# Attention scores s1 spread over the partitions by two DMAs through DRAM in place of matmuls and a copy

## The diff under test

The scores s1 are taken from the projection by a small ScalarE copy (`s1c`, 128x8), written to a row of DRAM by one DMA and read back into all 128 partitions by a second, into one of two halves of `s1bc`, both issued by SyncE. The order of the 1024 nodes in `s1bc` is now that of the nodes in DRAM, so the sign instructions read it with a permuted access pattern (a step of 8 elements). The stores of the output, on the same engine's queue, alternate with the DMAs of the last layer. The matmuls with `w1rep`, their weights and the copy from PSUM go, and one PSUM bank comes free.

```diff
--- before.py
+++ after.py
@@ -84,12 +84,10 @@
         wnat = [sb(f"wnat{g}", [D, D]) for g in range(2)]
         wtr = [sb(f"wtr{g}", [D, D]) for g in range(2)]
         acol = [sb(f"acol{g}", [D, 2]) for g in range(2)]
-        arep = [sb(f"arep{g}", [D, P]) for g in range(2)]
 
         wext = [sb(f"wext{g}", [P, 2 * G]) for g in range(2)]
         wconv = sb("wconv", [P, 4 * D])
         wstack = [sb(f"wstack{g}", [P, D]) for g in range(2)]
-        w1rep = [sb(f"w1rep{g}", [P, P]) for g in range(2)]
 
         lnsum = sb("lnsum", [P, T])
         cent = sb("cent", [P, T, D])
@@ -100,7 +98,9 @@
         h = sb("h", [P, 2, T, D])
         hT = sb("hT", [P, T // 2, P])
         hp = sb("hp", [P, 2, T, G + 2])
-        s1bc = sb("s1bc", [P, N])
+        s1c = sb("s1c", [P, 2, T])
+        s1bc = sb("s1bc", [P, 2, N])
+        s1_rows = nc.dram_tensor("s1_rows", [2, N], F32).ap()
         hc = sb("hc", [P, 2, T, 2 * D])
         ab = sb("ab", [P, T, D])
         soft = sb("soft", [P, 2, T, D])
@@ -147,7 +147,7 @@
         oc, osq = em1, en
 
         acc = ps("acc", [P, CH, 512])
-        tp = ps("tp", [P, 2, 512])
+        tp = ps("tp", [P, 512])
         pj = ps("pj", [P, 2, 512])
         MEANS = P
         MAXIMA = P + D
@@ -156,9 +156,9 @@
         def mask_bank(t):
             return acc[:, t % CH].bitcast(BF16).rearrange("p (j i) -> p j i", i=P)
 
-        names = """x_in0 x_in1 x_in2 w_in row_in const_g ident_g identb_g rows_ps rows_sb wt_ps wt_sb arep_sb wa_ps wa_sb
+        names = """x_in0 x_in1 x_in2 w_in row_in const_g ident_g identb_g rows_ps rows_sb wt_ps wt_sb wa_ps wa_sb
             mask_nat mask_tr maskT_dve maskT_act acc_free deg_ps deg_sb deg1_sb base_sb base2_sb
-            ln_sum ln_cent ln_sq ln_ss ln_var ln_rstd h_done tr_done hT_done pj_done s1_done hp_done s1bc_done hc_done
+            ln_sum ln_cent ln_sq ln_ss ln_var ln_rstd h_done tr_done hT_done pj_done s1c_done s1row_done hp_done s1bc_done hc_done
             ab_done e1_done ln1_done feat_done sc1_done sc_done
             smx_done mxt_done mcol_done diag_done mbc_done hm_done z08_done pre_done ex_done
             vq_done below_done c_done miss_done scm_done ee_done chE_done topcopy_done top_done rest_done low_done main_done
@@ -239,9 +239,26 @@
                 sync.dma_start(wconv[q, o + D:o + 2 * D], w_in["L1_gnn_W_neigh"]).then_inc(S["row_in"], 16)
             sync.dma_start(xs[:, 2:B], xv[:, 2:B]).then_inc(S["x_in2"], 16)
             ov = out.rearrange("b (p t) d -> p b (t d)", t=T)
-            for b in range(B):
+
+            def spread_s1(a):
+                n, par = att_item(*a), a[1] % 2
+                sync.wait_ge(S["s1c_done"], n)
+                sync.dma_start(s1_rows[par].rearrange("(p t) -> p t", t=T), s1c[:, par]).then_inc(S["s1row_done"], 16)
+                sync.wait_ge(S["s1row_done"], 16 * n)
+                sync.dma_start(s1bc[:, par], s1_rows[par:par + 1].to_broadcast([P, N])).then_inc(S["s1bc_done"], 16)
+
+            def store(b):
                 sync.wait_ge(S["x_done"], item(ATT3, b))
                 sync.dma_start(ov[:, b:b + 1], xs[:, b:b + 1]).then_inc(S["out_done"], 16)
+
+            for b in range(B):
+                spread_s1((ATT0, b))
+            for b in range(B):
+                if b >= 3:
+                    store(b - 3)
+                spread_s1((ATT3, b))
+            for b in range(B - 3, B):
+                store(b)
             sync.wait_ge(S["out_done"], 16 * B)
         W_IN, ROW_IN = 16 * 6, 16 * 12
 
@@ -632,9 +649,6 @@
 
 
             for g in range(2):
-                dve.wait_ge(S["w_in"], W_IN)
-                v.tensor_copy(arep[g][:], acol[g][:, 0:1].to_broadcast([D, P])).then_inc(S["arep_sb"], 1)
-            for g in range(2):
                 dve.wait_ge(S["wt_ps"], g + 1)
                 v.tensor_copy(wtr[g][:], acc[0:D, g, 0:D]).then_inc(S["wt_sb"], 1)
             dve.wait_ge(S["const_g"], 1)
@@ -646,7 +660,6 @@
                 for half in range(2):
                     q, o = slice(half * D, half * D + D), half * G
                     v.tensor_copy(wext[g][q, o:o + 2], acc[0:D, g, 128:130])
-                    v.tensor_copy(w1rep[g][q], acc[0:D, g, 256:256 + P])
                     v.tensor_copy(wstack[g][q], wnat[g][:] if g == 0 else wtr[g][:])
                     last = v.tensor_copy(wext[g][q, o + 2:o + G], wnat[g][:] if g == 0 else wtr[g][:])
                 last.then_inc(S["wa_sb"], 1)
@@ -725,25 +738,21 @@
             def hT_A(a, par):
                 if a and a[0] != CHAN:
                     act.wait_ge(S["tr_done"], tr_item(*a))
-                    s.activation(hT[:].rearrange("p k n -> p (k n)"), tp[:, 0], ACT.Copy,
+                    s.activation(hT[:].rearrange("p k n -> p (k n)"), tp[:], ACT.Copy,
                                  accum_out=hsum[:, par:par + 1]).then_inc(S["hT_done"], 1)
 
             def hp_A(a, par):
                 if not a or a[0] == CHAN:
                     return
                 act.wait_ge(S["pj_done"], tr_item(*a))
+                if a[0] in ATT:
+                    s.activation(s1c[:, par].rearrange("p (k t) -> p k t", k=2),
+                                 pj[:, :, 0:T // 2 * G].rearrange("p k (t g) -> p k t g", g=G)[:, :, :, 0], ACT.Copy)\
+                        .then_inc(S["s1c_done"], 1)
                 g, o = (2 * D, hc[:, par]) if a[0] == MEAN else (G, hp[:, par, :, 0:G])
                 s.activation(o.rearrange("p (k t) g -> p k t g", k=2),
                              pj[:, :, 0:T // 2 * g].rearrange("p k (t g) -> p k t g", g=g), ACT.Copy)\
                     .then_inc(S["hc_done" if a[0] == MEAN else "hp_done"], 1)
-
-            def s1_A(a):
-                if a and a[0] in ATT:
-                    if not very_first(a):
-                        act.wait_ge(S["below_done"], T * (att_item(*a) - 1))
-                    act.wait_ge(S["s1_done"], att_item(*a))
-                    s.activation(s1bc[:].rearrange("p (t k n) -> p k t n", k=2, n=P),
-                                 tp[:].rearrange("p k (t n) -> p k t n", n=P), ACT.Copy).then_inc(S["s1bc_done"], 1)
 
             def soft_A(a, par):
 
@@ -774,10 +783,11 @@
                 n = att_item(*b)
                 if j0 == 0:
                     act.wait_ge(S["hp_done"], n)
-                    act.wait_ge(S["s1bc_done"], n)
+                    act.wait_ge(S["s1bc_done"], 16 * n)
                     act.wait_ge(S["smx_done"], avg_item(*b))
                 for j in range(j0, j1):
-                    s.activation(below[:, j], s1bc[:], ACT.Sign, bias=hp[:, par, j, 1:2]).then_inc(S["below_done"], 1)
+                    s.activation(below[:, j].rearrange("p (t n) -> p t n", t=T),
+                                 s1bc[:, par].rearrange("p (n t) -> p t n", t=T), ACT.Sign, bias=hp[:, par, j, 1:2]).then_inc(S["below_done"], 1)
 
             def ee_B(b, par):
                 if b and b[0] == CHAN:
@@ -853,7 +863,6 @@
                     evac_M(m, half, 2)
                 hp_A(a, half)
                 below_B(b, other, 6, T)
-                s1_A(a)
                 soft_A(a, half)
                 if chan:
                     evac_M(m, half, 1)
@@ -876,7 +885,6 @@
             hT_A((0, 0), 0)
             hp_A((0, 0), 0)
             sq_A((0, 1))
-            s1_A((0, 0))
             below_B((0, 0), 0, 0, 2)
             hT_A((0, 1), 1)
             below_B((0, 0), 0, 2, 4)
@@ -885,7 +893,6 @@
             hp_A((0, 1), 1)
             below_B((0, 0), 0, 4, T)
             maskT_part(7)
-            s1_A((0, 1))
             run(act, step)
 
 
@@ -896,12 +903,9 @@
             def tr_A(a, par):
                 if not a or a[0] == CHAN:
                     return
-                if not very_first(a):
-
-                    pe.wait_ge(S["s1bc_done"], B if a[0] == MEAN else att_item(*a) - 1)
                 pe.wait_ge(S["h_done"], item(*a))
                 for t in range(T // 2):
-                    last = nc.tensor.transpose(tp[:, 0, t * P:(t + 1) * P],
+                    last = nc.tensor.transpose(tp[:, t * P:(t + 1) * P],
                                                h[:, par, 2 * t:2 * t + 2].rearrange("p t d -> p (t d)"), ident[:])
                 last.then_inc(S["tr_done"], 1)
 
@@ -919,13 +923,6 @@
                     o = t % 2 * g
                     last = mm(pj[:, t // 2, o:o + g], hT[:, t], w[:, 0:g], start=True, stop=True)
                 last.then_inc(S["pj_done"], 1)
-
-            def s1_A(a):
-                if a and a[0] in ATT:
-                    for k in range(2):
-                        q = slice(k * D, k * D + D)
-                        last = mm(tp[:, k], w1rep[a[0] // 3][q], hT[q].rearrange("p t n -> p (t n)"), start=True, stop=True)
-                    last.then_inc(S["s1_done"], 1)
 
             def mxt_B(b, par):
 
@@ -1010,12 +1007,8 @@
                 main_M(m, half, 6)
                 if wide:
                     proj_A(a, b)
-                elif within:
```

(9 more changed lines are left out.)

## What the kernel has to compute

```python
def gat(h_in, adj, W, a):            # layers 0 and 3
    h = h_in @ W                     # (W transposed in layer 3)
    s1, s2 = h @ a[:64, 0], h @ a[64:, 0]
    e = s1[:, :, None] + s2[:, None, :]
    e = where(e > 0, e, 0.2 * e)
    e = where(adj > 0, e, -9e15)
    return softmax(e, -1) @ h        # then elu (layer 0), relu (layer 3)

for layer in (gat0, mean1, channel2, gat3):
    h = maximum(layernorm(x), 0)
    x = x + layer(h, adj)
```

## The kernel as it stood

| what | value |
|---|---|
| time, median of 3 runs | 546.14 us (545.13 to 547.97) |
| the profiled execution, its own time | 548.57 us |
| its span | 546.4 us |
| TensorE busy (matmuls) | 458.9 us, 84% |
| VectorE busy | 473.4 us, 87% |
| ScalarE busy | 370.7 us, 68% |
| GpSimd busy | 81.7 us, 15% |
| chain that ended last | VectorE 44%, TensorE 22%, ScalarE 22% |
| DMA, mean over the span | 18 GB/s |

### Its profile

One profiled execution on the slowest core, in us unless ns is written; L12 is line 12 of the kernel. 1 busy time (PEld: TensorE's weight loads), 2 busy tenths in 40 slices (PEclk: granted clock), 3 DMA queues, 4 the chain that ended last, 5 costly groups with the idle time before them and its releaser, 6 DMA issues.

```text
span 546.4 us, 21874 instructions
## 1 busy us (share of the span) xinstructions
PE 458.9 (84%) x9940; PEld 426.6 (78%) x9940; DVE 473.4 (87%) x884; ACT 370.7 (68%) x819; POOL 81.7 (15%) x57
## 2 busy tenths in 40 slices
PE   1679999999989977884779898897997799999995
PEld 0459888988879866873668798886887689988895
DVE  3698999999985799899788999888798989999982
ACT  1555999999985654455665556654486689888962
POOL 2201101111101233232221001111011012222000
PEclk9967999999999999998778899798998899999998
DMA  7500000000000000000000000000000000000001
GB/s 254 214 2 2 4 4 2 4 3 4 4 3 2 4 2 2 2 3 1 2 2 1 1 2 2 1 3 1 1 2 3 2 22 15 12 23 22 23 24 39
DMA packets 3708, 9.88 MB, mean 18 GB/s; under 512 B 1056, under 2 KB 1056, under 8 KB 3104
## 3 DMA queue, kind: packets, MB, share of 16 engines
q1 hardware_dynamic: 2560, 4.26, 2.1%
q10 hardware_dynamic: 1056, 4.23, 2.0%
HBM read 6.39 MB, written 2.10 MB: 16 GB/s over the span
## 4 chain that ended last, share of the span: by engine, by line
DVE 44%; PE 22%; ACT 22%; issue 4%; POOL 2%; ACTq 0%; DVEq 0%
ACT below L780 11%; PE acc L978 6%; PE acc L981 6%; DVE rden L480 4%; DVE hits L397 4%; DVE hits L405 4%; PE acc L986 3%; PE pj L920 3%; DVE rest L442 3%; DVE var L316 2%; DVE cent L309 2%; DVE lnsum L303 2%; DVE low L450 2%; DVE num L466 2%; DVE att L492 2%
## 5 line engine op out<-in xcount | busy, mean ns | idle before, releaser
L978 PE MATMUL acc<-top,hits 128*128 128x65 bf16 x1024 | 193.9, 196 | 15.1 <-DVE hits L405 15.1
L978 PE MATMUL acc<-rest,hits 128*128 128x65 bf16 x1024 | 193.7, 196 | 0.0
L981 PE MATMUL acc<-low,hits 128*128 128x65 bf16 x1024 | 193.6, 195 | 0.0
L981 PE MATMUL acc<-rest,hits 128*128 128x65 bf16 x1024 | 193.6, 195 | 0.0
L981 PE MATMUL acc<-top,hits 128*128 128x65 bf16 x1024 | 193.5, 195 | 0.0
L978 PE MATMUL acc<-low,hits 128*128 128x65 bf16 x1024 | 193.4, 195 | 0.0
L986 PE MATMUL acc<-top,maskT 128*128 128x64 bf16 (+1 forms) x1024 | 147.8, 213 | 5.2 <-DVE low L450 5.2
L986 PE MATMUL acc<-rest,maskT 128*128 128x64 bf16 (+1 forms) x1024 | 147.5, 214 | 0.0
L986 PE MATMUL acc<-low,maskT 128*128 128x64 bf16 (+1 forms) x1024 | 147.2, 212 | 0.0
L780 ACT ACTIVATE below<-s1bc,hp 128x1024 int8<-128x1024 f32 x128 | 143.2, 1148 | 0.1
L273 POOL TENSOR_TENSOR rstd<-vare,mhalf 128x8 f32<-128x8 f32 x32 | 63.4, 1981 | 411.2 <-DVE vare L318 411.2
(11 more groups left out here) (146 smaller groups left out, 966.3 us busy)
## 6 DMA issues: line engine op xcount, KB each, us to landing
hits<-in_adj ACTq DMA_DIRECT2D x4, 1024.0 KB, 8.8
out_x<-x SPq DMA_DIRECT2D x8, 256.0 KB, 2.2
x<-in_x SPq DMA_DIRECT2D x1, 1536.0 KB, 14.8
x<-in_x SPq DMA_DIRECT2D x2, 256.0 KB, 2.9
acol<-in_L_gnn_a ACTq DMA_DIRECT2D x4, 0.2 KB, 2.5
wnat<-in_L_gnn_W ACTq DMA_DIRECT2D x2, 16.0 KB, 2.7
wconv<-in_L_gnn_W_self SPq DMA_DIRECT2D x2, 16.0 KB
wconv<-in_L_gnn_W_neigh SPq DMA_DIRECT2D x2, 16.0 KB
```

Source lines behind the costliest of these rows:

```text
L978: mm(acc[:, c, o:o + V], C[:, par, j, rowt], cuts[s_][:, j, 0:V], start=(j == 0 and s_ == 0), stop=False)
L981: last = mm(acc[:, c, o + V:o + VQ], miss[:, par, j, rowt], cuts[s_][:, j, V:VQ], start=False, stop=(j == T - 1 and s_ == 2))
```

## Measured

Run time went up by 21.2%.

| | before | after |
|---|---|---|
| time, median of 4 runs | 547.06 us (545.13 to 548.07) | 661.47 us (659.27 to 664.36) |
| span of the profiled execution | 546.4 us | 662.2 us |
| ScalarE busy | 370.7 us, 68% | 484.2 us, 73% |
| VectorE busy | 473.4 us, 87% | 476.0 us, 72% |
| TensorE busy (matmuls) | 458.9 us, 84% | 480.2 us, 73% |

The ratio is 1.2123, 95% interval 1.2077 to 1.217: the change makes the kernel 21% slower, by 114.4 us between the medians. The time lies inside the range of the prediction, 6.5 us under its upper end, and 27 us above its number. VectorE's work is the same as before, in a longer span; what grew is ScalarE's, by 113.5 us. TensorE's matmuls took 21.3 us more at a lower mean clock, but TensorE's share of the chain that ended last fell from 22% to 11%, so that is not where the time went.

What follows compares the result with a forecast made beforehand. The prediction took the attention layers' ring of VectorE and ScalarE, with its signs, as the bound: 546 us before, plus 80 strided signs, 2 small copies, 4 start, 2 last layer, gave 634 us, range 550 to 668 us.

Steps and rivals of the forecast that it cites:

- The ring of a step: In both attention layers, square, eight signs, last masks, sum and centring release each other; one item takes about 16.9 us.
- The size of the sign's growth: ScalarE's strided reads of s1bc: 0.67 us more per sign if it pays like VectorE, 80 us for 120 signs.
- Signs at twice their pace: Upper bound in the attention layers: 120 signs at twice about 1.04 us cost 125 us more, near 679 us.
- The removed copy and matmuls bring nothing: Per item, the 1.02 us copy stands before ScalarE's 0.93 us centring wait, outside the ring; TensorE isn't the limit.
- way to the other side: Strides cost ScalarE nothing, DMAs stay hidden, shorter work takes the layer-change waits: 543 us; chance of faster 0.09.
- The DMAs: Two in series per item, estimated 5 to 6 us, mostly fitting about 6 us before the next item's first sign.
- 8 us on top of strided signs: Added to the sum: small copies 2 us, DMAs behind the input load 4 us, last layer's stores 2 us.
- Strided signs hide much of the DMAs in the last layer: Stores ahead of five last-layer DMAs cost an estimated 1 us each, little of it seen if signs are slow.
- signs whose pattern costs nothing: Free stride for ScalarE's signs: only the added copies and DMAs count, 546 + 2 + 4 + 5 = 557 us.

## Afterwards

### Why the time rose by 114 us, and where the prediction was off

**The main cause.** Each attention item needs eight ScalarE instructions that take the sign of s1 + s2 over 1024 nodes. Since the change stores s1 in the order of the nodes in DRAM, they read it with 32 bytes between elements instead of one after the other. That alone takes a sign from 1.15 to 2.19 us: in the kernel before, with only this pattern put in, the time was 659.76 us against 544.96 us, 114.8 us more, and the whole change cost 114.4 us. With the DMAs kept and the pattern taken out (the columns then stand in the wrong order), a sign took 1155 ns and the kernel 557.78 us.

**Where the time lies.** The starts of the 32 layer-norm squares on ScalarE's timeline, one for each item and layer, cut the profiled executions in stages. Differences of those starts, in us:

| stage | before | DMAs, contiguous signs | pattern, no DMAs | the change |
|---|---|---|---|---|
| start to the 3rd square | 46.9 | 49.3 | 50.1 | 54.5 |
| 3rd to 10th, first attention layer | 117.2 | 118.8 | 173.7 | 174.0 |
| 10th to 26th, middle layers | 230.1 | 225.9 | 230.5 | 227.2 |
| 26th to 32nd, last attention layer | 105.6 | 110.1 | 142.0 | 143.4 |
| 32nd square to the end | 46.6 | 51.8 | 62.1 | 63.1 |
| span | 546.4 | 555.9 | 658.4 | 662.2 |

Each column is one profiled execution. That of the kernel before took 548.57 us, above the 544.96 us of the median, so the columns give 9.5 and 112.0 us where the medians give 12.8 and 114.8 us. Single steps also vary with no link to the DMAs: from the 10th to the 11th square it took 14.3 us in three of these columns and 12.8 us with the DMAs and contiguous signs, but 12.8 us too in the kernel before with 8 or 16 bytes between the elements. So 1.5 us of a difference of stages says little.

**The ring of a step: right, most of all in the first attention layer.** The prediction read that square, signs, VectorE's last masks, sum and centring release each other in a ring, so that each added microsecond of a sign lengthens the step. The chain that ended last shows the ring's closing part in the kernel before (start us, us, what; "issue" is time in which the engine, here ScalarE with the square, waited for nothing that the profile shows):

```profile
107.98 2.08 ACT below L780 x2
110.08 0.70 DVE hits L397
110.81 0.69 DVE hits L405
111.50 0.59 DVE lnsum L303
112.17 0.66 DVE cent L309
112.90 0.49 issue
113.39 2.17 ACT below L780 x2
```

Steps of the first attention layer went from about 16.7 to 24.9 us, 8.2 us more, and eight signs at 1.04 us more make 8.3 us. VectorE's waits for the signs went from 7.4 to 99.0 us in all. Elsewhere part of the growth fell into waits that were there before. With the pattern alone, the last attention layer gained 36.4 us for the 48 signs that grew by 49.9 us: its first three steps, which had taken 19.7, 19.9 and 17.5 us, gained 4.2, 4.2 and 6.0 us, and the later ones 7.3 us. The start gained 3.2 us for its eight signs.

**The size of the sign's growth: too small.** This is the term that was mis-sized. It was taken from VectorE, whose reduce of 512 elements takes 677 ns contiguous and 1013 ns with a distance of 256 bytes, which gave 0.66 ns for an element and 0.67 us for a sign. (The two reduces also differ in their outputs, 8 against 64 for each partition, so not all of the 0.66 ns need be the distance.) ScalarE pays 1.04 us for 1024 elements, 1.01 ns for each: two signs in a row take 4.21 us in place of 2.18 us. So the term of 80 us should have been 115 us. That a pattern which is slow on one engine is slow on the next was a fair warning, but the size did not carry over. Signs at twice their pace had been named as a bound, with 679 us, and that is nearly what they do. The time came out under it since not 120 signs but the worth of 110 lay on the path (114.8 us over 1.04 us), and since the other terms came to less than their 8 us. The range ended at 668 us, below that bound; that the measured 661.47 us still lies inside it owes something to luck.

The Trainium skill, page "SBUF — State Buffer", section "Door 1: The DMA port swizzle", says that SBUF is read in lines of 16 bytes and that an engine needs at least two hits in a line for full bandwidth. The runs agree with that: with 8 bytes between elements, two in a line, a sign took 1236 ns, close to the 1148 ns of contiguous elements, and with 16 bytes, one in a line, 2159 ns. The page also puts the free distance for fp32 at 4 elements; if a step of 4 elements is meant, the measurement with 16 bytes differs, and it decides.

**The removed copy and matmuls bring nothing: right inside an attention layer, not at the change of layers.** The prediction put their removal at nothing, and named the waits at the changes of layers only in its way to the other side, of 543 us. ScalarE's copy of 1.02 us stood in front of a wait for VectorE's centring. With it gone the wait grew from 0.93 to 1.98 us, with strided signs as with contiguous, and a step with contiguous signs stayed at 16.7 us in most of the first attention layer. But the last step of the middle layers, the first to project for the last attention layer, took 13.8 us in both kernels with the DMAs, against 16.5 us before and 16.3 us with the pattern alone. There ScalarE had waited 1.89 us for TensorE's two matmuls, then copied for 1.02 us, and only then emptied the banks of the main matmuls; now it empties them at once. The middle stage is 3.3 us shorter in the change than with the pattern alone. Some of it is paid back in the next step, where the signs wait for the DMA: 1.06 us in the change, 1.70 us with contiguous signs.

**The DMAs: right in size, and their parts come out near the estimates.** They take 1.4 + 3.7 = 5.1 us, where 5 to 6 us was estimated. The sum added 8 us on top of strided signs: 2 us for the small copies, 4 us at the start, 2 us in the last layer. Between the kernel with the pattern alone and the change the stages grew by 4.4 us at the start, where the first spread landed late behind the load of the input, by 0.3 us in the first attention layer, where the small copy delays the copy of hp by only 0.06 us, and by 2.4 us from the 26th square to the end. That is 7.1 us, of which the middle stage gives back 3.3 us. So the spans differ by 3.8 us, and the medians by 1.7 us; the ratios of the two kernels, 1.2123 and 1.209, lie in each other's intervals.

**Strided signs hide much of the DMAs in the last layer: right.** With contiguous signs the two last stages are 9.7 us longer than before, as a store comes ahead of the spreads on the same engine and the last item waits 3.63 us; with strided signs the DMAs add 2.4 us there. For signs whose pattern costs nothing the prediction gave 557 us, and the kernel with the DMAs and contiguous signs took 557.78 us. That it is so close is in part luck: the last layer cost more than the 5 us put there and the start less than 4 us (2.4 us), and the middle stage gave 4.2 us back. The two costs, 114.8 and 12.8 us apart, make 114.4 us together, not 127.6 us. So the 634 us missed 35 us in the signs and had some 8 us too many in the rest.

### What to carry to other kernels

When data is moved to another route, look at the order in which it arrives and who has to read it: a reader that runs eight times for each item and lies on the ring of a step pays for a poor order many times, here 8 us in each step of 17 us, while the order is made only once for each item by the writer (a writer that makes the other order was not tried). A row in the same trace that reads with a distance shows that there is a cost, but its size on another engine is to be measured there. And costs that hide behind the same wait must not be added (the DMAs cost 9.7 us from the last attention layer on beside short signs, 2.4 us beside long ones): first find the ring of the step, then ask which of the new delays still end last on it. Look at the changes of layers by themselves: the copy and the matmuls that were free inside a layer cost a step of 16.5 us 2.7 us there.

### What the runs showed of the hardware

- ScalarE reading fp32 from SBUF at 128x1024 took 1148 ns with the elements in a row, 1236 ns with 8 bytes between their starts, 2159 ns with 16 and 2188 ns with 32. From 16 to 32 bytes little is added. Eight rows of contiguous elements cost a ScalarE copy from SBUF nothing: 622 ns for 512 elements, against 633 ns in one row.
- Writes of 512 KB by DMA into a tile of the same partitions did not slow the signs by more than 7 ns in the mean: 1155 ns in the kernel with the DMAs, 1148 ns without. Pairs of signs during which such a DMA was issued took 2.18 to 2.26 us, pairs of the kernel before 2.17 to 2.28 us.
- A DMA that reads one row of 4 KB from DRAM into all 128 partitions, 512 KB in all, landed 3.7 us after its issue, and the 4 KB one ahead of it 1.4 us, or up to 4.5 us behind the load of the input.
